# A retention and transformer kernel on eight cores: the small work of a head laid over a step and a half, the next tile normalised before the transposes, output in 512 columns, eight feed-forward tiles beside the norm

## The diff under test

In retention the events of a head are spread over one and a half steps, with an A two gaps behind its S, and free gaps between M and V; what does not fit in a head's own step runs in the next one, and for the last head in the projection. The projection sums 15 heads, holds the bank, starts the next tile and only then adds the 16th head. In the first phase tile n + 1 is normalised ahead of the transposes of tile n, and the last groups of that phase come ahead of the router's set-up. The first load of the low-rank path's weights is earlier. The output of the other paths is read, made and written 512 columns at a time in place of 256, with three buffers in place of four. In attention the sum of exponentials starts with an addition of the first two blocks in place of a copy, and the first buffers of the big weight ring are opened one per head in place of all at once. In the second norm the mean is copied out of PSUM, and eight feed-forward tiles in place of six are summed beside the norm. The placements in SBUF are adapted to these sizes.

```diff
         stats(0)
+        finish(0)
         for n in range(kt):
-            finish(n)
+            if n + 1 < kt:
+                stats(n + 1)
+                finish(n + 1)
             if n + 3 < kt:
                 load(n + 3)
+            if n == 2:
+                self.ring.open(range(2), t_x[4])
             if n == 3:
-                self.ring.open(range(2), t_x[4])
-            if n == 4:
                 for piece in range(6):
...
                 self.t_fcol = self.dma("sp", "fcol", self.fcol[:, :], self.fb_d[:, W:])
-            if n + 1 < kt:
-                stats(n + 1)
             turn(n)
...
         self.ring.open(range(2, len(g.m["wr"])), t_x[kt - 1])
+        for f in [V(kt - 1)] + [a[2] for a in more]:
+            self.gap(f)
         self.t_p0 = [*xfree, *kfree]
+        self.hq_load(0)
         self.router_buffers()
...
         last = len(self.g.qc) - 1
-        left = [lambda: self.ret_var(h - 1, last)] if h > 0 else []
         T, U = (lambda: self.ret_kturn(h)), (lambda: self.ret_state(h))
         if last == 2:
-            ev = [[T], [S(0), *left], [U], [S(1), A(0)], [S(2), A(1)], [S(3), A(2), M(0)],
-                  [S(4), A(3)], [A(4), V(0), M(1)], [V(1), M(2)]]
+            ev = [[T], [S(0)], [S(1), U], [S(2), A(0)], [S(3), A(1)], [S(4), A(2)],
+                  [A(3), M(0)], [A(4)], [V(0), M(1)], [], [V(1), M(2)], [], [V(2)]]
         else:
-            ev = [[S(0)], [T, *left], [S(1)], [U], [S(2), A(0)], [A(1)], [A(2), M(0)],
-                  [V(0), M(1)]]
+            ev = [[S(0)], [T], [S(1)], [U], [S(2)], [A(0)], [A(1)], [A(2)],
+                  [M(0)], [], [V(0), M(1)], [], [V(1)]]
         return ev
...
         n = len(mains)
+        steps = nq * 2 + len(g.kc)
         ev = self.ret_events(h)
-        by_gap = [[e for k, e in enumerate(ev) if k * n // len(ev) == a] for a in range(n)]
+        rest = self.ret_events(h - 1)[steps:] if h > 0 else []
+        now = [(ev[k] + (rest[k] if k < len(rest) else [])) for k in range(steps)]
+        by_gap = [[e for k, e in enumerate(now) if k * n // steps == a] for a in range(n)]
         for a, main in enumerate(mains):
...
         chunk = [c for c, (col, w) in enumerate(g.qc) for _ in range(w // P)]
-        def tile(k):
+        begun = {}
+
+        def begin(k):
             q, i = k // on, k % on
-            w = self.pw[q]
-            b, tg = self.group(lambda hh: self.og[:, hh, i * P:(i + 1) * P],
-                               lambda hh: w[:, hh, :], W,
-                               [*self.t_pw[q], *[self.t_og[hh, chunk[i]] for hh in range(H)]])
-            self.t_proj = tg
+            w, b = self.pw[q], self.bank()
+            self.wait("pe", *self.t_pw[q], self.free[b],
+                      *[self.t_og[hh, chunk[i]] for hh in range(H - 1)])
+            for hh in range(H - 1):
+                self.nc.tensor.matmul(self.pb[b][:, :], self.og[:, hh, i * P:(i + 1) * P],
+                                      w[:, hh, :], start=(hh == 0), stop=False)
+            begun[k] = b
+            self.held.add(b)
+
+        def end(k):
+            q, i = k // on, k % on
+            w, b = self.pw[q], begun.pop(k)
+            self.held.remove(b)
+            self.wait("pe", self.t_og[15, chunk[i]])
+            tg = self.t_proj = self.done("pe", self.nc.tensor.matmul(
+                self.pb[b][:, :], self.og[:, 15, i * P:(i + 1) * P], w[:, 15, :],
+                start=False, stop=True))
             t = self.op("act", "act", sr[k % 3][:, :], self.pb[b][:, :], AF.Copy,
...
             sr_used[k % 3] = self.t_ssp[k % 3]
+        rest = [f for e in self.ret_events(15)[2 * len(g.qc) + len(g.kc):] for f in e]
         n = 4 * on
...
         for k in range(n):
-            self.gap(lambda: tile(k))
+
+            self.gap(lambda: begin(k))
+            if rest:
+                rest.pop(0)()
+            if rest and k > 0:
+                rest.pop(0)()
+            if k >= 1:
+                end(k - 1)
+            if k == n - 1:
+                end(k)
             if k == 0:
                 self.pw_load(1, self.v_used[g.kt - 1])
-            if k in (on - 1, 2 * on - 1):
-                self.pw_load(2 + k // on, self.t_proj)
+            if k in (on, 2 * on):
+                self.pw_load(1 + k // on, self.t_proj)
             if k == 1:
                 self.ffn_ring(0, self.main_last)
-                self.ret_var(15, last)
             if k >= 3 and nl < 32:
...
         if j == 0:
-            self.t_acc = self.op("dve", "copy", a, e, toks=(t, self.acc_used))
+            self.t_acc = None
+        elif j == 1:
+            t0, slot0, _ = self.t_e[h, 0]
+            self.t_acc = self.op("dve", "tt", a, self.er[slot0][:, :, :], e, op=ALU.add,
+                                 toks=(t0, t, self.acc_used))
+            self.t_e[h, 0] = (t0, slot0, self.t_acc)
         else:
...
                     self.wo_start((p - kp + 3) // 2)
+        if h < len(g.m["big"][0]):
+
+            self.big.open([h], *self.lead, self.t_msl[g.kt - 1])
         if h == 12:
...
         at, m = self.at, self.g.m
-        self.ys = [at(f"ys{i}", [P, 256], BF16, m["y"][i]) for i in range(4)]
-        self.yh = [at(f"yh{i}", [P, 256], BF16, m["y"][i] + 0.5) for i in range(4)]
-        self.yx = [at(f"yx{i}", [P, 256], F32, m["y"][i] + 1) for i in range(4)]
-        self.yz = [at(f"yz{i}", [P, 256], F32, 1.75 + i) for i in range(2)]
-        self.t_yin, self.y_used, self.t_yz = {}, [self.t_proj] * 4, None
+        self.ys = [at(f"ys{i}", [P, W], BF16, m["y"][i]) for i in range(3)]
+        self.yh = [at(f"yh{i}", [P, W], BF16, m["y"][i] + 1) for i in range(3)]
+        self.yx = [at(f"yx{i}", [P, W], F32, m["y"][i] + 2) for i in range(3)]
+        self.yz = at("yz", [P, W], F32, 1.75)
+        self.t_yin, self.y_used, self.t_yz = {}, [self.t_proj] * 3, None
         self.y_next = 0
-        for u in range(4):
+        for u in range(3):
             self.y_load(u)
...
         g = self.g
-        q, i, k = u // g.on, u % g.on, u % 4
-        rows, cols = slice(i * P, (i + 1) * P), slice(q * 256, (q + 1) * 256)
+        q, i, k = u // g.on, u % g.on, u % 3
+        rows, cols = slice(i * P, (i + 1) * P), slice(q * W, (q + 1) * W)
         self.t_yin[u] = [
...
                      *self.t_ssp),
-            self.dma("sp", f"yh{k}", self.yh[k][:, :], self.h_sp[rows, cols], self.t_hs[u]),
+            self.dma("sp", f"yh{k}", self.yh[k][:, :], self.h_sp[rows, cols],
+                     *[self.t_hs[(2 * q + a) * g.on + i] for a in range(2)]),
             self.dma("sp", f"yx{k}", self.yx[k][:, :],
...
     def y_gap(self, h, a, n):
-        total = 8 * self.g.on
+        total = 4 * self.g.on
         while self.y_next < min(total, total * (h * n + a + 1) // (12 * n)):
...
     def y_unit(self, u):
-        q, i, k = u // self.g.on, u % self.g.on, u % 4
+        q, i, k = u // self.g.on, u % self.g.on, u % 3
         ts, th, tx = self.t_yin.pop(u)
-        z, x = self.yz[u % 2][:, :], self.yx[k][:, :]
+        z, x = self.yz[:, :], self.yx[k][:, :]
         t = self.op("dve", "stt", z, self.ys[k][:, :], self.nm2[:, i:i + 1], self.yh[k][:, :],
...
         self.y_used[k] = self.dma("sp", f"yo{k}",
-                                  self.out[i * P:(i + 1) * P, q * 256:(q + 1) * 256], x,
-                                  self.t_yz)
+                                  self.out[i * P:(i + 1) * P, q * W:(q + 1) * W], x, self.t_yz)
         self.y_next = u + 1
-        if 1 <= u and u + 3 < 8 * self.g.on:
-            self.y_load(u + 3)
+        if 1 <= u and u + 2 < 4 * self.g.on:
+            self.y_load(u + 2)
     def y_stored(self):
-        return [(self.dsem[f"yo{k}"], 16 * 2 * self.g.on) for k in range(4)]
+        return [(self.dsem[f"yo{k}"], 16 * len(range(k, 4 * self.g.on, 3))) for k in range(3)]
     def slots_s(self):
...
         S = self.S[0]
-        t = self.op("act", "act", self.m2[:, :], S[:, 0, 0:sl], AF.Square, toks=(self.t_st,))
+        t = self.op("act", "act", self.m2[:, :], S[:, 0, 0:sl], AF.Square, toks=(self.t_lnst,))
+        t_mn = self.op("act", "act", self.mn[:, :], S[:, 0, 0:sl], AF.Copy, toks=(self.t_lnst,))
         t = self.op("dve", "tt", self.m2[:, :], S[:, 1, 0:sl], self.m2[:, :], op=ALU.subtract,
-                    toks=(t,))
+                    toks=(t, t_mn))
+        self.Sfree[0] = t
         t = self.op("act", "act", self.m2[:, :], self.m2[:, :], AF.Ln, bias=self.c_eps, toks=(t,))
...
             lt = self.l2t[c2 % 2]
-            t = self.op("dve", "tt", lt[:, :], self.x2[:, c2, :], S[:, 0, 0:sl], op=ALU.subtract,
+            t = self.op("dve", "tt", lt[:, :], self.x2[:, c2, :], self.mn[:, :], op=ALU.subtract,
                         toks=(t_rs, self.t_x2[c2], lt_used[c2 % 2]))
...
                 bias=self.cv[:, 5, c2:c2 + 1], scale=self.cv[:, 4, c2:c2 + 1], toks=(t,))
-        self.Sfree[0] = t
     def ff1(self):
...
             return self.t_hg[ft]
```

(38 more changed lines are left out.)

## The program it belongs to

```python
# x: (4, 2048, 2048) float32, 16 heads of 128
xn = _layernorm(x, axis=-1)
# retention
q, k, v = jnp.split(xn @ w_qkv, 3, axis=-1)
q, k = _xpos(q), _xpos(k)                       # rotation and position scale
scores = jnp.einsum('bhtd,bhsd->bhts', q, k) * D ** (-0.5) * mask   # decay, causal
y = jnp.einsum('bhts,bhsd->bhtd', scores, v)
yn = (yg - mu) / jnp.sqrt(var + EPS)            # per head; then gn_weight, gn_bias
s = (jax.nn.silu(xn @ w_g) * yn) @ w_proj
# router: argmax of xn @ w_router.T picks one of three paths per token
out0 = xn + simple_bias
out1 = xn + xn @ w_down.T @ w_up.T
out2 = transformer_layer(xn, ...)               # causal attention, then ff 2048-8192-2048 with gelu
g = _silu(where(d == 0, out0, where(d == 1, out1, out2)))
return x + s * g
```

## Baseline

| | |
|---|---|
| time before, median of 3 runs | 2109.49 us (2074.69 to 2183.87) |
| profiled execution, its own time | 2070.35 us |
| its span, slowest core (core 2) | 2068.4 us |
| spans of the even cores | 2060.0 to 2068.4 us |
| spans of the odd cores | 2004.7 to 2012.0 us |
| TensorE matmuls busy | 1783.7 us (86%) |
| VectorE / ScalarE busy | 926.8 us (45%) / 661.3 us (32%) |
| mean granted TensorE clock, core 2 | 0.952 |

### Its profile

How to read it: one execution, slowest core, us unless ns; L and a number is a source line. 1 busy time by engine, 2 the same in 40 slices (tenths; PEclk the granted TensorE clock), 3 DMA queues, 4 the chain that set the end, 5 groups by cost and what they waited for, 6 DMA issues and landing times.

```text
span 2068.4 us, 27405 instructions; the slowest of 8 cores (2004.7 to 2068.4 us)
## 1 busy us (share of the span) xinstructions
PE 1783.7 (86%) x9150; PEld 889.5 (43%) x9274; DVE 926.8 (45%) x1621; ACT 661.3 (32%) x1070; POOL 184.8 (9%) x315
## 2 busy tenths in 40 slices
PE   5758788877887889888999799989988899999995
PEld 2434344443443444444444344444443444445553
DVE  5357784564345552443311488878894400000000
ACT  2223321433234332445443344444452321110000
POOL 0000000000000000000100100000110021112321
PEclk9988999998999999999999899999998999999998
DMA  9568863547535533304652967575559699999972
GB/s 253 139 124 153 189 161 68 116 81 113 171 63 121 116 88 70 83 25 95 141 142 47 191 140 176 133 161 135 149 94 177 89 157 172 170 171 171 167 128 32
DMA packets 151406, 267.39 MB, mean 129 GB/s; under 512 B 18578, under 2 KB 91538, under 8 KB 149970
## 3 DMA queue, kind: packets, MB, share of 16 engines
q0 software_dynamic: 43728, 151.67, 44.1%
q1 hardware_dynamic: 106226, 113.77, 19.6%
q10 hardware_dynamic: 1296, 0.01, 0.0%
HBM read 371.87 MB, written 37.17 MB: 198 GB/s over the span
## 4 chain that ended last, share of the span: by engine, by line
PE 66%; DVE 11%; DMA 9%; issue 8%; ACT 5%; DVEq 0%; POOL 0%; SPq 0%; ACTq 0%; POOLq 0%
PE pB L260 17%; PE pA L260 16%; PE pM L260 15%; PE pA L1712 4%; PE pB L1712 3%; PE pM L1712 3%; DVE S L247 2%; DMA a_yx<-xp 1%; DMA h_sp<-a_hk 1%; DVE a_hz L247 1%; PE pA L1592 1%; DMA a_yh<-h_sp 1%; ACT L247 1%; DVE a_acc L247 1%; ACT a_rs L247 1%
## 5 line engine op out<-in xcount | busy, mean ns | idle before, releaser
L260 PE MATMUL pA<-a_xn,a_wr 128*128 128x512 bf16 (+1 forms) x807 | 162.2, 354 | 13.1 <-DVE a_swt L247 7.5
L260 PE MATMUL pB<-a_xn,a_wr 128*128 128x512 bf16 (+1 forms) x746 | 160.8, 371 | 11.1 <-DVE a_swt L247 6.9
L260 PE MATMUL pM<-a_xn,a_wr 128*128 128x512 bf16 (+1 forms) x777 | 155.9, 355 | 14.1 <-DVE a_hz L247 6.2
L247 ACT ACTIVATE a_er<-S 128x928 bf16<-128x928 f32 x80 | 75.5, 944 | 152.7 <-DVE S L247 152.3
L260 PEld LDWEIGHTS pA<-a_xn,a_wr 128*128 128x128 bf16 x816 | 79.7, 100 | 86.3 <-issue 28.5
L260 PEld LDWEIGHTS pB<-a_xn,a_wr 128*128 128x128 bf16 x752 | 76.2, 104 | 87.1 <-issue 39.6
L260 PEld LDWEIGHTS pM<-a_xn,a_wr 128*128 128x128 bf16 x784 | 77.4, 101 | 83.8 <-issue 28.5
L260 PE MATMUL pB<-a_vw,a_xn 128*128 128x512 bf16 x466 | 110.4, 388 | 1.6 <-DVE a_swt L247 0.6
L247 DVE TENSOR_TENSOR S<-S,a_cb 128x928 f32<-128x928 f32 x80 | 89.7, 1125 | 39.7 <-PE S L1392 39.6
L260 PE MATMUL pA<-a_vw,a_xn 128*128 128x512 bf16 x408 | 99.5, 398 | 7.8 <-DMA a_vw<-rv 5.8
L217 POOL DMA_DIRECT2D a_wb<-f x128 | 69.1, 559 | 350.0 <-PE pM L260 51.2
(11 more groups left out here) (306 smaller groups left out, 2989.6 us busy)
## 6 DMA issues: line engine op xcount, KB each, us to landing
a_wb<-f POOLq DMA_DIRECT2D x128, 512.0 KB, 15.1
a_tab<-tab SPq DMA_DIRECT2D x96, 256.0 KB, 4.3
a_rx<-xp SPq DMA_DIRECT2D x20, 512.0 KB, 6.8
a_yx<-xp SPq DMA_DIRECT2D x80, 128.0 KB, 3.6
out_tok<-a_yx SPq DMA_DIRECT2D x80, 128.0 KB, 2.8
a_vw<-rv POOLq DMA_DIRECT2D x16, 512.0 KB, 10.1
a_wr<-rq POOLq DMA_DIRECT2D x16, 512.0 KB, 6.3
a_wr<-rk POOLq DMA_DIRECT2D x16, 512.0 KB, 6.9
```

The costliest lines, as they stand in the source:

```text
L247: return self.done(e, f(*args, **kw))
L260: inst = self.nc.tensor.matmul(self.pb[k][:, 0:w], lhs(ct), rhs(ct), start=(ct == 0), stop=(ct == CT - 1))
```

## Expected

TensorE, busy for 86% of the span, was taken as the bound. Waits gave 82 us and the clock 15, less 37 for surfacing waits: 60 off the profiled 2,070, so 2,010 us, 8 times in 10 within 1,975 to 2,075.

## Timing with the edit

The edit hardly moved the run time (-0.48%).

The changed kernel took 2069.2 us (median of 21 runs), the kernel before, run beside it, 2078.93 us: a ratio of 0.9952, 95% interval 0.9934 to 0.9971. These are the spans by core of the changed kernel; before, the even cores took 2060.0 to 2068.4 us and the odd ones 2004.7 to 2012.0.

A forecast was written before the change was run, and what follows sets the result against it.

The forecast's parts named there:

- ScalarE's table switches: Retention: variance between the gate's groups, up to two more switches a head, 1.28 us each; kernel 2,085 us; no own chance.
- waits of value products for scores: Retention: attention-times-value products wait 32.2 and 28.6 us for masked scores; 40 of those 61 us taken off.
- those for squares: Retention: variance sums wait for the squares, 13.0 us on one bank alone; 20 us taken off over three banks.
- waits that surface: Whole kernel: waits expected to appear behind the removed ones; 37 us given back.
- That 15: Retention: clock lowered by waits costs 30 us if each of 16 heads has one such group; half taken.
- the waits for the exponentials: Transformer attention: value products wait 28.9 us; spreading weight loads over heads and halving transfers should take 14 us.
- the tile normalised ahead: First phase: VectorE's serial work per tile stays; of 28.7 us of waits, 13.4 is start-up; 5 us taken.
- the eight tiles beside the norm: Second norm: eight feed-forward tiles summed beside it give 3 us.

## Looking back

### Why the prediction was wrong

The main cause of the measured outcome is that the kernel has two kinds of cores, and the new event list of retention made one kind faster and the other slower. The even cores fell from 2060-2068 us to 1988-1998, the odd cores rose from 2005-2012 to 2063-2067, and the kernel's time is that of the slowest, so 2078.93 us became only 2069.2. With the odd cores' old event list put back alone the kernel took 2019.8 us against 2084.45 of the kernel before beside it, ratio 0.97 (0.9648 to 0.9753). That 2069.2 us lie within the stated range of 1,975 to 2,075 is luck: the range was worked out from core 2, which took 1994.6 us, and the time was set by cores that got slower.

- **The step that failed: the sum of core 2 was taken for that of the kernel, and what the change does on the odd cores was put at nothing.** The prediction read every row from core 2, the slowest, summed 60 us of gain and wrote 2,010 us. Core 2 took 1994.6 us. But the odd cores stood only some 56 us below it (2068.4 less 2012.0), run another list of events, and no row of theirs was read. That gap alone would have spared the forecast, with the odd cores left at 2012; they lost 57 us.
- **What the list does on odd cores.** Their step has two query, two gate and four key groups. The old list had the mean and variance mostly among the key groups; the new one put the first variance and the second mean between the two gate groups, beside the low-rank work, in the crowded half of the step, and left most key gaps light. In the trace three banks in a row then waited on ScalarE and VectorE, and a head around 665 us took 44.3 us where one took 35.7 before: 2.7 us more of TensorE's busy time, at a granted clock of 0.92 in place of 1.00, and 5.9 us more idle. With mean and variance later still, among the key groups, a head took 34.8 us: within the heads the lag was free, the place was not.
- **The rival that the prediction named, ScalarE's table switches, was real, on the cores that were not looked at.** It said up to two more switches a head, 1.28 us each, and 2,085 us for the kernel. The loads rose from 36 to 65 on core 5 and from 38 to 66 on core 2. With the logarithm and exponential replaced by copies on the odd cores, those fell from about 2064 to about 2020 us, and a head from 44.3 to 38.9. That took away 60 loads (65 to 5) and not only the 29 added ones, so of the 8.6 us that a head grew by, the added switches made at most 5.4 and the order at least 3.2; the exact division is open. On core 2, with 28 more loads, the heads still got 5.6 us shorter (47.9 to 42.4), and 47.9 again with its old list put back. A page of the Trainium skill, "ScalarE: Activation LUTs", section "Table sets: the hidden batching unit", says to batch activation calls by table set, all of one before the next. The traces agree on the odd cores: heads of 44.3 us with 65 loads, 34.8 with 37, the variances among the key groups.
- **The terms on core 2.** The waits of value products for scores fell by 59 us (60.8 to 1.8), where 40 was forecast, and those for squares from 28.7 on the three banks to 3.7 in the rows listed, where 20 was taken off. Against that stood one new wait of 25.1 us and 28.5 us of waits for the gate's activation; 37 us had been set aside for waits that surface. That is 30 us net where 23 was forecast (40 and 20 less 37). TensorE's busy time fell by another 24.7 us (1783.7 to 1759.0) as its granted clock rose from 0.952 to 0.968, where 15 had been added. That 15 came from a group of 5.30 us set against 3.45; the same timeline has the usual group at 3.6, so the excess was 1.7 us and not 1.85. Core 2 gained 74 us in all: the size forecast for it was too small, not too large.
- **The other terms.** For the waits for the exponentials (output in 512 columns, spread weight loads), the tile normalised ahead and the eight tiles beside the norm, 14, 5 and 3 us had been added. In the changed kernel the stretch behind retention is 14.4 us shorter on core 2, and the waits for the exponentials fell by 13.7 (28.9 to 15.2), close to the term. The first head began 12.2 us earlier, but VectorE then waited 25.9 us for the rotation tables where it had waited 14.1; this is the new wait of 25.1 us. The start ran into a load, on the odd cores too (12.6 to 29.6 us on core 5). With both old event lists and all the rest of the change, the even cores took 2058.5 to 2065.7 us: the retention stretch lost most of what start and end had gained.
- **What stays open.** With the odd cores repaired the untouched even cores took 2005 to 2018 us in place of 1988 to 1998. The kernel before, run beside that, was itself 14 us slower on the even cores than in its profile, so this may be no effect of the repair. Contention for memory is another candidate: in the changed kernel core 5 moved 169 GB/s from 1800 to 1900 us, with core 2 at 168, and 200 from 1900 to 2000, when core 2 was down to 62. No run isolated it.

### What to carry to other kernels

When cores run different programs, list the span of each kind, read the change's rows on each, and remember that a gain on the slowest kind counts only down to the next: here some 56 us. An early start is worth what its loads allow: here the 12 us won before the first head went into a longer wait for the tables. When small work is moved later in a software pipeline, look at which gap it lands in: what engine queue, what buffer and what activation table its neighbours use there. A later place among the key groups cost a head nothing (34.8 us against 35.7), one between two users of another table that share its banks 8.6 us.

### What was not expected of the hardware

A table load did not run ahead of the activation that needs it: in the changed kernel ScalarE stood idle for 1.29 us until the gate's group ended, and only then loaded the table for 1.28 us, with the bank held meanwhile. From the end of one set's last activation to the start of the next set's first, the switch took 1.32 us (673.45 to 674.77). Behind 4.1 us of short waits (1.19, 2.39 and 0.55) the next 16-matmul group took 5.69 us in place of 3.6, at a mean granted clock of 0.63. And in the feed-forward layer with the odd cores repaired, an odd core's DMA engines were busy all the time at 169 GB/s while TensorE was busy for 76% of the time and waited for weights; in the changed kernel engines just as busy moved 200 GB/s in a stretch in which core 2's load fell to 62, so a full busy share was no fixed rate.
